# A decoder's cross attention: fp16 parts of the probabilities transposed by DMA

## The chip, the core and the metric

The kernel runs on one core of a Trainium2 chip. A core has five engines with an instruction stream each: TensorE (PE, with its weight loads shown as PEld), VectorE (DVE), ScalarE (ACT), GpSimd (POOL) and SyncE (SP, which here issues all DMA transfers). They meet only at semaphores. The metric is the device time of one execution in microseconds, least is best.

## The reference, cut to what matters

Two decoder layers over x (2 x 256 rows of 512) and a context (2 x 512 rows of 512). The change concerns the cross attention of the second layer:

```python
q = rmsnorm((x @ Wq.T).reshape(B, 256, 32, 128), qw)      # 32 query heads of 128
k = rmsnorm((ctx @ Wk.T).reshape(B, 512, 8, 128), kw)     # 8 heads of keys and values,
v = (ctx @ Wv.T).reshape(B, 512, 8, 128)                  # each used by 4 query heads
scores = einsum('bhqd,bhkd->bhqk', q, k) / sqrt(128) + mask
out = einsum('bhqk,bhkd->bhqd', softmax(scores), v)
x = layernorm(x + out.reshape(B, 256, 4096) @ Wo.T)
```

## The kernel before

Products that need more than one pass of fp32r are made of three: a tensor is split into a high part (rounded on ACT) and a low part (what is left, subtracted on DVE or POOL), and `product` issues high x low, low x high, high x high.

The kernel runs through the layers in order: the first layer (to about 75 us), projections of the second layer's self attention (to 110 us), a loop over 8 context tiles that holds the self attention and, beside it, keys and values of the cross attention (to 288 us), projection and layer norm (to 320 us), the cross attention (to 743 us), and the experts' feed forward (to the end).

The cross attention has 8 groups g (one per key and value head). A group has 8 units u: batch b = u // 4, query head j = u % 4. A unit has two halves q of 128 query rows, each against 512 keys. Groups 1 to 6 are a hardware loop. For each unit, before the change:

- PE `unit_scores`: 2 x 3 matmuls of 512 columns into banks 0 and 1.
- DVE `scores_max`: adds the mask, writes the negated scores to px and their minimum to xmx (L1494); ACT `scores_exp`: the exponential in place, with the row sums (L963).
- DVE `probs_norm`: reciprocal of each row sum (L1501) and px times it (L1503).
- PE `transpose_unit`: 8 transposes of 128 x 128 into banks 2 and 3 (L2029); ACT `probs_high` rounds them to pth (L969), DVE `probs_low` makes ptl (L1509), both from the bank.
- PE `unit_output`: 4 x 3 matmuls of 256 columns into bank 4 (L1684 to L1686); ACT `output_high`, DVE `output_low` split the result (L974, L1514).

The units are staggered by one: at step u, PE transposes unit u, makes the scores of u+1, and then the output of u. Beside them stand, spread over the steps by hand, the queries of the next group (`query_chunk` at steps 2 to 5, the ACT and DVE work of `query_square`, `query_sum`, `query_rows`, `transpose_queries`, `query_high`, `query_low`, and `query_power` on POOL), the projection of finished tiles (`project` at steps 6, 7, 0, 1, `add_projection` on DVE), and the splits of the next weights and of the next keys and values (ACT: wqh, woh, kh, vh; POOL: wql, wol, kl, vl). Wq and Wo of a group come by one 1 MB DMA each into one staging buffer, stg. In the last group there are no queries to prepare, and scores run two units ahead with banks 5 and 6 as a second pair.

The order on every engine is the order of the code, so an instruction that waits holds up all behind it.

The self attention in front already transposes its probabilities by DMA: ACT and DVE write two fp16 parts (phl), and SP issues one transpose of 768 columns per unit (L409).

## Time and profile before

| | |
|---|---|
| median of 3 runs | 784.06 us (782.31 to 785.9) |
| profiled execution, its own time | 781.6 us |
| its span in the trace | 779.8 us, 14031 instructions |
| PE busy | 711.4 us (91%) |
| DVE busy | 594.0 us (76%) |
| ACT busy | 477.5 us (61%) |
| POOL busy | 331.5 us (43%) |
| chain that ended last, by engine | PE 55%, DVE 14%, DMA 9%, ACT 9%, issue 7%, POOL 5% |

Busy times are unions of an engine's instructions; a share is of the span. A matmul's duration overlaps with the next one's, so the spacing of starts is what a matmul costs. The chain is followed back from the last instruction through whatever released each step.

### The profile page before, as it was taken

How to read it: one execution, taken by the hardware profiler on the slowest of the kernel's cores; microseconds unless marked ns; L12 is line 12 of the kernel's file. 1: busy time of each engine (PE TensorE's matmuls, PEld its weight loads, DVE VectorE, ACT ScalarE, POOL GpSimd, SP SyncE). 2: the span in 40 equal slices, each digit the busy share in tenths (PEclk: the TensorE clock that was granted, in tenths of full speed). 3: DMA queues.
4: the chain of work that ended last, by engine and by line, in shares of the span. 5: the costliest groups of instructions: out<-in, count | busy, mean ns of one | idle time of the engine just before them, and what ended most of it. 6: DMA issues, size and time to landing. Idle time of an engine off the chain costs nothing.

```text
span 779.8 us, 14031 instructions
## 1 busy us (share of the span) xinstructions
PE 711.4 (91%) x4191; PEld 579.3 (74%) x4191; DVE 594.0 (76%) x1531; ACT 477.5 (61%) x995; POOL 331.5 (43%) x322
## 2 busy tenths in 40 slices
PE   5888988888988759899999999999999999999895
PEld 2355866666666547688888888888888888888784
DVE  4778666777777637878879879789788788798866
ACT  2852347778888753677576666676665665766610
POOL 0165985555555354343344145234324341522323
PEclk9889999999999979999999999999999999999998
DMA  8720305344444551030110111011101101030101
GB/s 315 268 109 4 131 8 89 74 87 91 94 84 94 120 127 55 1 108 2 55 55 2 54 54 54 0 54 54 39 15 54 54 0 54 0 108 0 43 2 54
DMA packets 73042, 51.92 MB, mean 67 GB/s; under 512 B 52976, under 2 KB 57584, under 8 KB 73008
## 3 DMA queue, kind: packets, MB, share of 16 engines
q1 hardware_dynamic: 73008, 51.50, 23.6%
q8 instruction: 17, 0.28, 0.2%
q14 instruction: 17, 0.14, 0.1%
HBM read 37.86 MB, written 1.05 MB: 50 GB/s over the span
## 4 chain that ended last, share of the span: by engine, by line
PE 55%; DVE 14%; DMA 9%; ACT 9%; issue 7%; POOL 5%; SPq 1%; DVEq 0%; ACTq 0%; POOLq 0%
PE bank L1684 14%; PE bank L1686 14%; PE bank L1685 14%; DMA ptb<-phl 7%; PE bank L2029 7%; DVE ptl L1509 2%; DMA ctxn<-in_ctx 2%; DVE phl L1349 2%; DVE px L1494 1%; ACT wqh L826 1%; POOL wkl L503 1%; ACT px L963 1%; POOL wvl L508 1%; PE bank L1997 1%; PE bank L1707 1%
## 5 line engine op out<-in xcount | busy, mean ns | idle before, releaser
L963 ACT ACTIVATE px<-px,small 128x512 f32<-128x512 f32 x128 | 91.5, 717 | 121.8 <-DVE small L1494 121.8
L612 POOL TENSOR_TENSOR wol<-stg,woh 128x512 fp32r<-128x512 f32 x32 | 40.4, 1296 | 113.3 <-ACT woh L923 113.3
L1509 DVE TENSOR_TENSOR ptl<-bank,pth 128x512 fp32r<-128x512 f32 x128 | 82.2, 683 | 5.6 <-ACT pth L969 4.5
L627 POOL TENSOR_TENSOR small<-small,half 128x4 f32<-128x4 f32 x32 | 36.1, 1128 | 116.3 <-DVE small L1472 116.3
L1494 DVE CUSTOM_DVE_ANT_0 px<-bank,mk 128x512 f32<-128x512 f32 x128 | 82.9, 682 | 1.6 <-PE bank L1686 1.6
L1684 PE MATMUL bank<-ptl,vh 128*128 128x256 f32 x256 | 74.8, 292 | 5.6 <-DVE ptl L1509 3.7
L1685 PE MATMUL bank<-pth,vl 128*128 128x256 f32 x256 | 72.2, 282 | 0.0
L1686 PE MATMUL bank<-pth,vh 128*128 128x256 f32 x256 | 72.2, 282 | 0.0
L2029 PE MATMUL bank<-cst,px 128*128 128x128 f32 x512 | 70.4, 278 | 1.1 <-DVE px L1503 1.0
L969 ACT ACTIVATE pth<-bank 128x512 fp32r<-128x512 f32 x128 | 69.5, 596 | 1.7 <-PE bank L2029 0.9
L1503 DVE TENSOR_SCALAR px<-px,small 128x512 f32<-128x512 f32 x128 | 62.6, 489 | 4.5
L1383 DVE CUSTOM_DVE_ANT_0 rowp<-bank,bias 128x128 f32<-128x128 f32 (+1 forms) x128 | 40.6, 354 | 30.8 <-PE bank L1870 27.4
L2029 PEld LDWEIGHTS bank<-cst,px 128*128 128x128 f32 x512 | 57.4, 142 | 5.8 <-DVE px L1503 3.1
L834 ACT ACTIVATE rowp<-rowp,nrm 128x128 f32<-128x128 f32 (+1 forms) x128 | 51.9, 450 | 9.2 <-DVE nrm L1383 8.8
L1684 PE MATMUL bank<-kl,qth 128*128 128x512 f32 x128 | 56.2, 439 | 0.6 <-DVE qtl L1484 0.6
L1514 DVE TENSOR_TENSOR otl<-bank,oth 128x256 fp32r<-128x256 f32 x64 | 27.0, 421 | 38.5 <-ACT oth L974 38.1
L1684 PEld LDWEIGHTS bank<-ptl,vh 128*128 128x128 f32 x256 | 48.6, 190 | 8.7 <-issue 7.4
L1349 DVE SCALAR_TENSOR_TENSOR phl<-rowp,phl 128x384 f16<-128x384 f32 x64 | 42.4, 663 | 12.6 <-ACT phl L841 12.1
L1684 PE MATMUL bank<-wql,xth 128*128 128x512 f32 x128 | 51.1, 399 | 0.7 <-ACT yb L941 0.7
L1684 PE MATMUL bank<-wol,oth 128*128 128x512 f32 x128 | 50.4, 394 | 1.0 <-issue 1.0
L1686 PE MATMUL bank<-kh,qth 128*128 128x512 f32 x128 | 50.7, 396 | 0.0
L1685 PE MATMUL bank<-wqh,xtl 128*128 128x512 f32 x128 | 50.5, 395 | 0.0
(248 smaller groups left out, 2097.6 us busy)
## 6 DMA issues: line engine op xcount, KB each, us to landing
stg<-in_wqT SPq DMA_DIRECT2D x8, 1024.0 KB, 5.5
stg<-in_woT SPq DMA_DIRECT2D x8, 1024.0 KB, 5.2
waraw<-in_waT SPq DMA_DIRECT2D x1, 3072.0 KB, 15.4
ctxn<-in_ctx SPq DMA_DIRECT2D x2, 1024.0 KB, 13.8
ctr<-in_ctxT SPq DMA_DIRECT2D x8, 256.0 KB, 2.9
wkraw<-in_wkT SPq DMA_DIRECT2D x1, 2048.0 KB, 7.7
wvraw<-in_wvT SPq DMA_DIRECT2D x1, 2048.0 KB, 8.0
m<-in_m0T SPq DMA_DIRECT2D x2, 512.0 KB, 3.7
```

Of the source, the lines that this page charges most:

```text
L834: act.activation(r, r, ACT.Exp, scale=-1.0, bias=nrm[:, 2 * (u % 2) + q:2 * (u % 2) + q + 1])\
L963: act.activation(px[k][:], px[k][:], ACT.Exp, scale=-1.0, bias=xmx[:, k:k + 1], accum_out=xz[:, k:k + 1]).then_inc(s_exp, 1)
L969: act.activation(pth[:, :, q * P:(q + 1) * P], bank[2 + q][:].rearrange("p (k q) -> p k q", q=P), ACT.Copy).then_inc(p_high, 1)
L1349: dve.scalar_tensor_tensor(phl[:, u % 2, 1, :], r, PSCALE, phl[:, u % 2, 0, :], ALU.mult, ALU.subtract).then_inc(phl_ready, 1)
L1383: dve.tensor_tensor_reduce(rowp[:, u % 2, cols], bank[1 + u % 2][:, cols], bias[:, u // 2 % 2, cols], -1.0, 3e38, ALU.add, ALU.min, nrm[:, ...
L1494: dve.tensor_tensor_reduce(px[k][:], of[:], mk[:, q, :], -1.0, 3e38, ALU.add, ALU.min, xmx[:, k:k + 1]).then_inc(s_max, 1)
L1503: dve.tensor_scalar(px[k][:], px[k][:], xzi[:, k:k + 1], None, ALU.mult).then_inc(p_norm, 1)
L1509: dve.tensor_tensor(ptl[:, :, cols], bank[2 + q][:].rearrange("p (k q) -> p k q", q=P), pth[:, :, cols].bitcast(F32), ALU.subtract).then_i ...
L1684: pe.matmul(into, lh, rl, start=first, stop=False)
L1685: pe.matmul(into, ll, rh, start=False, stop=False)
L1686: return pe.matmul(into, lh, rh, start=False, stop=last)
L2029: ins = pe.transpose(bank[2 + q][:, n * P:(n + 1) * P], px[k][:, n * P:(n + 1) * P], ident)
```

## The change

In the cross attention, the probabilities are no longer normalised, transposed on PE and split out of a bank. ACT makes their high part in fp16 in rows (`rows_high`: px times 32768 over the row sum), DVE the low part (`rows_low`), and SP issues two DMA transposes per unit (one per half, 1024 columns of fp16: high and low part) into pt16, which `unit_output` reads. The values are two fp16 parts as well, scaled by 32768 over a bound on their size: DVE takes the largest magnitude of each context tile in the self-attention loop (`values_max`), one matmul sums it over the partitions, and `output_high` and `output_low` multiply by vback to take both scales out again. The scaled values are written once more by POOL (vsc). The freed banks 2 and 3 hold scores, so that these run two units ahead in all groups. Wq and Wo have staging buffers of their own. The order of the work on every engine is written anew. The core of the diff:

```diff
+        p16 = [x2(f"p16{n}", [P, 2, 2, S2], F16) for n in range(2)]
-        vh = x2("vh", [P, B, S2 // P, HD], F32R)
-        vl = x2("vl", [P, B, S2 // P, HD], F32R)
+        vh = x2("vh", [P, B, S2 // P, HD], F16)
+        vl = x2("vl", [P, B, S2 // P, HD], F16)
...
+            def transpose_parts(g, u):
+                for q in range(2):
+                    sp.wait_ge(r_low, g * 16 + 2 * u + q + 1)
+                    if not (isinstance(g, int) and g * 8 + u < 2):
+                        sp.sem_inc(sp_passed, 1)
+                        sp.wait_ge(a_done, g * 8 + u - 1)
+                    sp.sem_inc(sp_passed, 1)
+                    sp.dma_start_transpose(pt16[u % 2][:, q].rearrange("p a k i -> p (a k) i"),
+                                           p16[u % 2][:, q].rearrange("p a k -> p (a k)"))\
+                        .then_inc(d_px[2 * (u % 2) + q], 16)
...
             def values_low(g, b):
+                pool.wait_ge(v_scale, CT + 4)
+                pool.tensor_tensor(vsc[:, b], vf[:, b * C:(b + 1) * C, bass.ds(g * HD, HD)],
+                                   vscale.unsqueeze(2).broadcast_to([P, C, HD]), ALU.mult)\
+                    .then_inc(vx_split, 1)
+                pool.wait_ge(vx_split, g * 4 + 2 * b + 1)
                 pool.wait_ge(vx_high, g * 2 + b + 1)
-                pool.tensor_tensor(vl[:, b], vf[:, b * C:(b + 1) * C, bass.ds(g * HD, HD)],
-                                   vh[:, b].bitcast(F32), ALU.subtract).then_inc(vx_split, 1)
+                pool.tensor_tensor(vl[:, b], vsc[:, b], vh[:, b], ALU.subtract).then_inc(vx_split, 1)
...
-            def probs_high(g, u):
+            def rows_high(g, u):
+                act.wait_ge(z_inv, 2 * (g * 8 + u) + 2)
                 for q in range(2):
-                    act.wait_ge(p_psum, g * 16 + 2 * u + q + 1)
-                    act.activation(pth[:, :, q * P:(q + 1) * P], bank[2 + q][:].rearrange("p (k q) -> p k q", q=P),
-                                   ACT.Copy).then_inc(p_high, 1)
+                    k = 2 * (u % 2) + q
+                    if not (isinstance(g, int) and g * 8 + u < 2):
+                        act.wait_ge(d_px[k], 16 * (g * 4 + u // 2))
+                    act.activation(p16[u % 2][:, q, 0, :], px[k][:], ACT.Copy, scale=xzi[:, k:k + 1]).then_inc(r_high, 1)
...
+            def values_max(i):
+                dve.wait_ge(v_out, i * 2 + 2)
+                dve.tensor_reduce(vmax[:, bass.ds(i, 1)], vf[:, bass.ds(i, 1), :], AX_X, ALU.max, apply_absolute_value=True).then_inc(v_scale, 1)
...
-            def probs_norm(g, u):
+            def row_scales(g, u):
+                s = slice(2 * (u % 2), 2 * (u % 2) + 2)
+                dve.wait_ge(s_exp, g * 16 + 2 * u + 2)
+                dve.tensor_scalar(xzs[:, s], xz[:, s], 1.0 / PSCALE, None, ALU.mult).then_inc(z_inv, 1)
+                dve.wait_ge(z_inv, 2 * (g * 8 + u) + 1)
+                dve.reciprocal(xzi[:, s], xzs[:, s]).then_inc(z_inv, 1)
+
+            def rows_low(g, u):
                 for q in range(2):
                     k = 2 * (u % 2) + q
...
+                    dve.wait_ge(r_high, g * 16 + 2 * u + q + 1)
+                    dve.scalar_tensor_tensor(p16[u % 2][:, q, 1, :], px[k][:], xzi[:, k:k + 1], p16[u % 2][:, q, 0, :],
+                                             ALU.mult, ALU.subtract).then_inc(r_low, 1)
...
+                    if u < 7:
+                        row_scales(g, u + 1)
+                    elif more:
+                        row_scales(g + 1, 0)
                     if u:
                         output_low(g, u - 1)
...
-            def transpose_unit(g, u):
...
+                    if u < 6:
+                        unit_scores(g, u + 2)
+                    elif more:
+                        unit_scores(g + 1, u - 6)
                     unit_output(g, u)
```

How the rows of the instruction streams moved, at three places.

DVE in a loop group, one unit (step 3) before. The small tile is a row's sum, minimum or scale; px are the scores and probabilities, oth and otl the output's parts:

```order
L1501 RECIPROCAL small<-small 128x1
L1503 TENSOR_SCALAR px_140<-px_140,small 128x512
L1501 RECIPROCAL small<-small 128x1
L1503 TENSOR_SCALAR px_141<-px_141,small 128x512
L1513 REGISTER_ALU
L1514 TENSOR_TENSOR otl<-bank,oth 128x256
L1477 TENSOR_TENSOR yb<-yb,small 128x512
L1509 TENSOR_TENSOR ptl<-bank,pth 128x4x128 x2
```

The same in the changed kernel (step 4), p_128 being a buffer of p16 and the ISA rows with px the maxima:

```order
L1559 TENSOR_SCALAR small<-small 128x2
L1560 ISA
L1561 RECIPROCAL small<-small 128x2
L1572 SCALAR_TENSOR_TENSOR otl<-bank,small,oth 128x256
L1567 SCALAR_TENSOR_TENSOR p_128<-px_146,small,p_128 128x512
L1567 SCALAR_TENSOR_TENSOR p_128<-px_134,small,p_128 128x512
L1535 TENSOR_TENSOR yb<-yb,small 128x512
L1542 TENSOR_TENSOR qtl<-bank,qth 128x4x128
L1549 REGISTER_ALU
L1553 ISA px_144,small<-bank,mk 128x512
```

The pass of px times its scale is gone, the two ptl of a bank are replaced by two operations that read px and p16, and the query work stands between them and the maxima.

ACT in a group around the split of Wo (woh), before:

```order
L963 ACTIVATE px_132,small<-px_132,small 128x512
L920 ISA
L921 REGISTER_ALU
L923 ACTIVATE woh<-stg 128x1024 x2
L937 REGISTER_ALU
L939 REGISTER_ALU
L941 ACTIVATE yb<-bank 128x512
```

and after, with oth the output's high part and p_128 the high part of the probabilities:

```order
L993 ACTIVATE px_134,small<-px_134,small 128x512
L949 REGISTER_ALU
L951 ACTIVATE woh<-woraw 128x1024
L1006 ACTIVATE oth<-bank,small 128x256
L997 ISA
L1002 ACTIVATE p_128<-px_146,small 128x512
L1002 ACTIVATE p_128<-px_134,small 128x512
```

The two halves of woh now stand at two steps, each between a unit's exponentials and the next high parts.

POOL at the start of the cross attention, before. small is a query tile's power here:

```order
L475 TENSOR_TENSOR stat<-stat,half 128x1
L622 TENSOR_TENSOR vl<-vf,vh 128x512
L475 TENSOR_TENSOR stat<-stat,half 128x1
L622 TENSOR_TENSOR vl<-vf,vh 128x512
L627 TENSOR_TENSOR small<-small,half 128x4 x4
```

and after:

```order
L654 TENSOR_TENSOR small<-small,half 128x4 x2
L645 TENSOR_TENSOR vsc<-vf,small 128x512
L650 TENSOR_TENSOR vl<-vsc,vh 128x512
L654 TENSOR_TENSOR small<-small,half 128x4 x2
L645 TENSOR_TENSOR vsc<-vf,small 128x512
L650 TENSOR_TENSOR vl<-vsc,vh 128x512
```

The powers of the third and fourth query tile moved behind the values' first remainder.

## Rows read from the trace of the kernel before

**Rows 1.** Page, parts 1 and 5: busy times, and the self attention's maxima.
```profile
PE 711.4 (91%) x4191; PEld 579.3 (74%) x4191; DVE 594.0 (76%) x1531; ACT 477.5 (61%) x995; POOL 331.5 (43%) x322
...
L1383 DVE CUSTOM_DVE_ANT_0 rowp<-bank,bias 128x128 f32<-128x128 f32 (+1 forms) x128 | 40.6, 354 | 30.8 <-PE bank L1870 27.4
```

**Rows 2.** Busy time by stretch, one loop group: stretch, length, engines, clock, DMA.
```profile
429.10:483.24 54.14, 53.98 (x321) 47.01 (x321) 44.49 (x109) 34.85 (x77) 20.26 (x16) 1.00 0.12 39
```

**Rows 3.** Chain of waits, in the order of time: start, us, what.
```profile
374.96 1.28 PE bank L2029 x8
...
645.70 1.29 PE bank L2029 x8
```

**Rows 4.** Timeline of PE, step 0 of a group: start, us, engine, line.
```profile
483.24 1.29 PE L2029 MATMUL bank<-cst,px 128*128 128x128 f32 x8 [0.16 <-DVE px L1503]
484.28 0.47 PE L1684 MATMUL bank<-kl,qth 128*128 128x512 f32 x1
...
485.75 0.39 PE L1684 MATMUL bank<-wol,oth 128*128 128x512 f32 x1
...
488.47 0.28 PE L1684 MATMUL bank<-ptl,vh 128*128 128x256 f32 x1
...
489.90 1.04 PE L2029 MATMUL bank<-cst,px 128*128 128x128 f32 x8
```

**Rows 5.** Timeline of DVE, the same step.
```profile
485.40 1.29 DVE L1509 TENSOR_TENSOR ptl<-bank,pth 128x512 fp32r<-128x512 f32 x2
486.60 0.68 DVE L1494 CUSTOM_DVE_ANT_0 px<-bank,mk 128x512 f32<-128x512 f32 x1
...
488.18 0.17 DVE L1501 RECIPROCAL small<-small 128x1 f32<-128x1 f32 x1 [0.27 <-ACT px L963]
...
488.88 0.16 DVE L1501 RECIPROCAL small<-small 128x1 f32<-128x1 f32 x1
```

**Rows 6.** ACT: two lines' durations (ns, min/median/max), and its timeline.
```profile
L857 ACT ACTIVATE kf<-bank,nrm x16: 667/680/692, 123.6 to 287.1; 128x512 f32 x12, 128x512 f32<-128x512 f32 x4
...
L865 ACT ACTIVATE vf<-bank x16: 584/588/590, 126.4 to 287.7; 128x512 f32 x12, 128x512 f32<-128x512 f32 x4
...
483.47 0.62 ACT L928 ACTIVATE kh<-kf 128x512 fp32r x1
...
529.64 2.00 ACT L826 ACTIVATE wqh<-stg 128x1024 fp32r<-128x1024 f32 x2
```

**Rows 7.** Timelines of DVE and of POOL, operations on SBUF that meet.
```profile
518.57 0.68 DVE L1477 TENSOR_TENSOR yb<-yb,small 128x512 f32<-128x512 f32 x1
...
532.28 1.59 DVE L1477 TENSOR_TENSOR yb<-yb,small 128x512 f32<-128x512 f32 x1
...
530.77 5.50 POOL L603 TENSOR_TENSOR wql<-stg,wqh 128x512 fp32r<-128x512 f32 x4 [0.43 <-ACT wqh L826]
...
69.31 2.64 DVE L1253 SCALAR_TENSOR_TENSOR d<-d,f,rsel 128x512 f32<-128x512 f32 x2
...
65.70 5.70 POOL L481 TENSOR_TENSOR wal<-waraw,wah 128x512 fp32r<-128x512 f32 x4
```

**Rows 8.** Tile ptb and DMA issues: SP's instruction in ns, landing in us.
```profile
L409 SPq DMA_TRANSPOSE ptb<-phl x64: 1209/1212/1991, 114.8 to 283.0; - x64
...
DMA to landing us min/median/max: 2.7/2.7/6.5
...
stg<-in_wqT SPq DMA_DIRECT2D x8, 1024.0 KB, 5.5
```

**Rows 9.** By stretch: first output product's end to group 1's; last group's first to last.
```profile
327.64:381.61 53.97, 53.69 (x314) 46.55 (x313) 45.92 (x110) 35.61 (x77) 25.94 (x21) 0.97 0.18 60
707.42:742.82 35.40, 32.27 (x208) 28.20 (x206) 29.71 (x73) 21.92 (x50) 12.12 (x10) 1.00 0.08 24
```

**Rows 10.** Timeline of POOL, the third query tile's power.
```profile
318.01 1.01 POOL L627 TENSOR_TENSOR small<-small,half 128x4 f32<-128x4 f32 x1 [2.73 <-DVE small L1472]
```

**Rows 11.** The line of the keys' reduce on DVE, ns.
```profile
L1390 DVE TENSOR_REDUCE nrm<-yb x16: 672/683/687, 117.2 to 271.0; 128x4 f32<-128x512 f32 x16
```

More of the change, by code:

```diff
@@ L32 @@
 PSCALE = 32768.0
+TINY = 1e-30
 VW = 3 * D1 + 2
@@ new lines, in sp_group @@
+            def sp_group(g, more, most):
+                first = isinstance(g, int) and g == 0
+                for u in range(8):
+                    if u < 7:
+                        transpose_parts(g, u + 1)
+                    elif more:
+                        transpose_parts(g + 1, 0)
+                    if u == 2:
+                        if not first:
+                            sp.wait_ge(o_done, g * T)
+                        sp.dma_start(woraw[:], wo_g[:, bass.ds(g * J, J), :]).then_inc(d_wo, 16)
+                    if u == 6 and most:
+                        sp.wait_ge(q_done, g * T + 2 * T)
+                        sp.dma_start(wqraw[:], wq_g[:, :, bass.ds(g * D + 2 * D, D)]).then_inc(d_wq, 16)
+                    if u == 6 and more and not most:
+                        sp.wait_ge(q_done, T * G)
+                        sp.dma_start(wbraw[:], wbT.rearrange("(c p) n -> p c n", p=P)).then_inc(d_wb, 16)
@@ L607, in _, with wo_low @@
             wq_low(0)
-            def wo_low(g):
-                for j in range(J):
+            def wo_low(g, chunks):
+                for j in chunks:
                     pool.wait_ge(wo_high, g * 2 + j // 2 + 1)
-                    pool.tensor_tensor(wol[:, j, :], stg[:, j, :], woh[:, j, :].bitcast(F32), ALU.subtract)\
+                    pool.tensor_tensor(wol[:, j, :], woraw[:, j, :], woh[:, j, :].bitcast(F32), ALU.subtract)\
                         .then_inc(wo_split, 1)
@@ L1415, in dve_body @@
                         key_rows(u // 2 - 1)
+                    if u == 6 and not first:
+                        values_max(i - 1)
                     if u == 7:
@@ L1530, in _ @@
             query_rows(2, 0)
-            probs_norm(0, 0)
+            query_sum(3, 1)
+            row_scales(0, 0)
+            query_rows(3, 1)
+            rows_low(0, 0)
             scores_max(0, 1)
@@ L1968, in _ @@
                 ins.then_inc(gemm_done, 1)
+                if t == 0:
+                    pe.wait_ge(v_scale, CT + 2)
+                    pe.matmul(bank[6][:, 0:1], oneb[:], vbound, start=True, stop=True).then_inc(v_summed, 1)
                 if t + 2 < T:
@@ L2021, in transpose_unit @@
[L2021 to L2030 removed]
+                    product(bank[2 * (u % 2) + q][:], qth[:, b, j, cols], qtl[:, b, j, cols], kh[:, b, :], kl[:, b, :],
+                            True, True).then_inc(s_done, 1)
```

326 lines of the change are left out of this document (144 added, 182 removed).

## The prediction

> **What bounds it now.** I read the page first, then the cross-attention loop by stretches, then one group instruction by instruction. By the page, PE is busy for 91% of the span and DVE for 76% [rows 1]. The stretch view of one loop group is sharper: PE is busy for 53.98 of 54.14 us at full granted clock, DVE for 44.49, ACT for 34.85, POOL for 20.26, with DMA at 0.12 [rows 2]. The chain of waits runs through PE in every group and repeats each 54.15 us (five periods between its two rows, 374.96 to 645.70) [rows 3]. So a group costs what PE's program costs. The profiled execution took 781.6 us (span 779.8); the median of the runs is 784.06. I sum against the former and add the difference to the median.
>
> **PE's part.** A matmul of 512 columns starts every 0.227 us (485.75 to 488.47 is twelve), one of 256 columns every 0.119 (488.47 to 489.90 is twelve). Eight transposes hold PE for 1.04 us after a wait and for 0.79 otherwise, and the first score product behind them is 0.08 late [rows 4]. The change takes away the 64 transposes of probabilities in a group: 8 x (0.8 to 1.0 + 0.08), about 7.5 us. The 96 output products keep their count; in fp16 I give them 0.113 instead of 0.119 (at 512 columns a column costs 0.44 ns, so 256 cannot be much under 0.113), 0.6 us a group. Bounds: 0 if fp16 gains nothing, 1.1 if it went below that by as much again. PE's program becomes about 54.15 - 7.5 - 0.6 - 0.5 (small waits) = 45.5 us. If PE stayed the bound, eight groups would give back some 65 us.
>
> **DVE and ACT's part.** I don't think it stays the bound. In the new order DVE runs, for each unit: row_scales(u+1), output_low, rows_low(u+1), query work, scores_max(u+2), and then row_scales(u+2) at once. That one needs both exponentials of u+2, which need both maxima. So DVE, ACT, DVE, ACT, DVE stand in line, once per unit, however many banks there are. Piece by piece: from the first maximum's start to the end of the second exponential is 2.28 us (486.60 to 488.88; the old order needs only the first exponential at 488.18) [rows 5]. The two small operations take 0.17 each with 0.03 between, then rows_high on ACT. That has a scale from memory; such a copy out of a bank takes 680 ns (L857), without one 588 (L865), so I add 0.10 to the 0.62 of kh: 0.72, first result 1.16 us after row_scales began [rows 6]. rows_low is two SBUF operands and 512 columns, 0.60 per start like its neighbours (485.40 to 486.60 is two) [rows 5]. Sum: 2.28 + 1.16 + 1.20 = 4.65 us a unit, 37.2 a group.
>
> On it come, a group: four query_rows and four query_low at 0.60, 4.8 us, since they stand between rows_low and the maxima (query_sum and add_projection lie in the wait for the exponentials). Then what ACT does between exp(u+2) and rows_high(u+2): the half woh at units 3 and 4 (0.95 each by the pair of 2.00 [rows 6], less 0.15 of slack: 0.8 each), kh and both wqh at unit 7 (2.3), two vh and one kh (0.4 each): together 5.1. That is 47.1, already over PE's 45.5.
>
> **Collisions with POOL.** query_rows takes 0.68 when POOL is idle and 1.59 while POOL works on wql (530.77 to 536.27); a pair of two-input operations at 69.31 takes 2.64 beside the wal stream, against 1.29 for a pair that reads a bank [rows 5, 7]. The pair removed (ptl) read a bank; the pair added (rows_low) reads SBUF twice. And POOL's weight remainders start exactly when ACT has made a high part, which in the new order is just ahead of rows_high. I count: unit 0 against wql 1.5, units 1 and 2 against vl and kl 0.4 each, units 4 and 5 against wol 1.3 each, unit 6 against the new vsc 1.1, unit 7 against vl 0.4: 6.4 us. Least 0, most 16 pairs at 1.35, 21.6; I take the sum by places, because each place has a named partner. The loop is then 53.5 us against 54.15: 0.65 less, or 4 us over the six looped groups.
>
> The Trainium skill (SBUF — State Buffer, "SBUF: two separate sides") calls the port pair of DVE and GpSimd an exclusive lock, held for a whole instruction by whichever starts first. The 1.59 and 2.64 agree with waiting for an instruction's end. By that rule a rows_low that starts first costs DVE nothing and holds POOL back instead; at units 6 and 2 that would take some 1 us off the group, 8 us off the whole.
>
> **DMA's part.** The old transposes (768 columns of fp16) hold SP for 1.21 us each and land after 2.7 [rows 8]. A new one has 8 blocks of 128 where the old had 6, so I scale: 1.6 us of SP and 3.5 to 3.8 to landing, two a unit. From the first rows_low to both landed is then 5.4 us. The output product that needs them stands more than a whole unit (6.7 us) later on PE, so they are hidden in the loop, also behind a 1 MB weight load, which lands in 5.5 us and is issued twice a group on the same queue [rows 8]. SP itself: 3.2 of 6.7 us a unit. DMA costs nothing in the loop (0 to 1 us a group), and its latency in full where nothing covers it, at the start and at the end.
>
> **The start.** Before, the first output product ends at 327.64, where the first stretch of [rows 9] begins. The new order puts query_power(2) on POOL behind values_low(0,0), which waits for ACT's vh, which now stands behind the third query's square. The row at 318.01 shows when that power ran [rows 10]; I get 325.1. Then query_rows(2), query_sum(3), row_scales(0,0), POOL's next power and query_rows(3) stand ahead of rows_low(0,0) on DVE: 330.7, or 331.4 with POOL's vsc in the way. Issue and landing 5.4, the product 1.44: 338.3. That is 10.7 us late (4 if ACT is earlier than I think, 13 at most). Group 0 took 53.97 us from there [rows 9]; by the chain it takes about 51.3 (it has no wol early on). Net 8.
>
> **The last group.** It took 35.40 us from first to last output product [rows 9]; PE has no query chunks there, so the old order was already on such a chain. The new one: units of 5.9, 5.3, 4.7, 4.7, then 6.9 and 7.3 (woh half and wbh on ACT, wol and wbl on POOL), and 9.2 for the last with its landing, less the 4.7 before the first product: 39.3. 4 us more (0 to 7). Behind it the raraw load is issued only after the last transpose and ACT waits for it ahead of the last output_high: 1 us (0 to 2).
>
> **Self-attention.** Eight reduces of 1024 columns are added on DVE. L1390 takes 683 ns for 512, so I take 1.2 us each, 9.6 in all as the upper bound. They stand where DVE idles; L1383 has 27.4 us of idle, most of it behind the score products, over 64 units [rows 1, 11]. I take 1 us. The scale of the values (one reduce, one matmul of one column, three small operations) lies beside the projection of 2.7 us a tile: nothing; without that cover 1 us.
>
> **Sum.** +8 start, -4 loop, +4 last group, +1 load, +1 self-attention: +10 us. 781.6 becomes 791.6, and for the median 784.06 + 10 = 794.
>
> **Rivals.**
> A. The forecast, DVE and ACT's chain at 52 to 56 us a group: 785 to 810. Chance 0.58.
> B. The other side: the same chain, but the collisions mostly miss (POOL drifts to where DVE reads banks), 47.5 us a group. It decides once the six places cost less than 4 us in sum. 8 x (53.5 - 47.5) = 48 less: 746. If half of them miss, 770. For it: POOL is busy for only 20.26 of 54.14 us [rows 2], and ptl never suffered. Against: the partners are released by the very instructions that stand ahead. Chance 0.20.
> C. PE stays the bound at 45.5: 8 x 8 = 64 less, 730. It needs ACT and DVE to overlap where the order forbids it. Chance 0.08.
> D. The transposes come late: if one holds SP or the rings for 3 us (the slowest old one landed in 6.5 us [rows 8]), SP alone takes 6 us a unit, and every weight load adds to it: 57 us a group, 794 + 28 = 822. For it: all data goes through one queue, whose share is 0.12 now [rows 2] and rises with 16 blocks a unit. Chance 0.14.
>
> A change of 0.5% (4 us) is about what a measurement of this kernel can tell from none. Below 780.1 are B, C and a thin edge of A: 0.28. From 780.1 to 788: 0.13, out of A. Above: 0.59. The range goes from 760 (into B) to 814; A alone has 785 to 810.
>
> **What would show it.** In the profile after, PE no longer busy throughout a group but with idle time ahead of score products or outputs, and the chain of waits through px, exponentials and rows_low: A or B. rows_low with a median near 0.68 and a maximum near 1.6 to 2: A; a mean under 0.8: B. The period between groups is the test: 53.5 for A, 47.5 for B, 45.5 for C, and PE waiting for the DMA of pt16 in all groups for D. The first output product should end near 338. If rows_high takes 0.6, the forecast is 1 us a group too long; if the small operations need more than 0.2 each, it is too short.

## The result and the profile after

The changed kernel takes 825.45 us (median of 4 runs, 822.79 to 826.98) against 784.98 for the kernel before: 1.051 times as long, 95% interval 1.046 to 1.056. I had forecast 794, with a range up to 814: the direction is right, the size is wrong by 31 us. In the table of experiments f2 alone has slow executions, two of six (761.7 and 761.3 us), and its median and ratio leave them out. The profiled execution of after has a span of 825.0 us, 45.2 more than before.

The page of after, parts 1, 2 and 5 (engine busy us, share, instructions; granted clock in 40 slices; lines):

```profile
PE 676.9 (82%) x3680; PEld 514.8 (62%) x3680; DVE 595.3 (72%) x1416; ACT 500.9 (61%) x995; POOL 351.0 (43%) x338
...
PEclk9979989999999879799999998998998998999898
...
L1567 DVE SCALAR_TENSOR_TENSOR p<-px,small,p 128x512 f16<-128x512 f32 x128 | 129.1, 1048 | 12.6 <-ACT p L1002 6.9
L1553 DVE CUSTOM_DVE_ANT_0 px<-bank,mk 128x512 f32<-128x512 f32 x128 | 84.7, 685 | 28.0 <-PE bank L1739 27.1
L1737 PE MATMUL bank<-wol,oth 128*128 128x512 f32 x128 | 60.1, 470 | 39.1 <-DVE otl L1572 26.6
```

PE lost 34.5 us of work against [rows 1] and the kernel still became longer: PE now stands idle, and L1737 with wol and oth (the projection's first product) has a new wait of 26.6 us for otl, the low part of the output. The same view by stretch, of after (length, engines, clock, DMA share and GB/s): group 0, one looped group, the last group.

```profile
345.69:402.52 56.83, 45.74 (x245) 35.42 (x243) 43.19 (x91) 37.44 (x78) 24.84 (x20) 0.97 0.53 117
487.90:545.82 57.92, 49.17 (x258) 38.56 (x257) 43.69 (x92) 37.87 (x77) 22.73 (x19) 0.94 0.50 109
747.12:787.88 40.76, 29.02 (x150) 21.77 (x150) 27.02 (x61) 23.35 (x49) 12.30 (x9) 0.92 0.54 119
```

Against [rows 2] a looped group has 57.92 us instead of 54.14. No engine is busy throughout: PE has 49.17, DVE 43.69. The clock of 1.00 has become 0.94, so part of those 49.17 is the same work, done slower.

Where the 45.2 us of the span are, by the ends of the first and last output products (345.69, 402.52, 747.12, 787.88 against 327.64, 381.61, 707.42, 742.82 of [rows 9]):

| | before | after | difference | forecast |
|---|---|---|---|---|
| to the end of the first output product | 327.64 | 345.69 | +18.0 | +10.7, and 1 for self-attention |
| group 0 | 53.97 | 56.83 | +2.9 | -2.7 |
| groups 1 to 6 | 325.8 | 344.6 | +18.8 | -4 |
| last group | 35.40 | 40.76 | +5.4 | +4 |
| the rest | 37.0 | 37.1 | +0.1 | +1 |

The largest part of the miss is in the looped groups. The direction is right for the whole only: the loop, which was to gain 4 us, lost 18.8. The time from row_scales of one unit to that of the next (starts of L1559) gives the length of every step; step 0 goes from the scales of unit 1 to those of unit 2. I set it beside the forecast, whose terms fall on the steps so by the kernel's order: 4.65 everywhere, 0.6 for each piece of query work, the extras of ACT where DVE meets them, and the collisions. The row of after is one looped group, whose step 0 begins at 506.54.

| us by step | 0 | 1 | 2 | 3 | 4 | 5 | 6 | 7 | sum |
|---|---|---|---|---|---|---|---|---|---|
| forecast | 8.45 | 5.45 | 5.45 | 5.25 | 7.95 | 7.95 | 6.95 | 6.05 | 53.5 |
| after | 12.08 | 5.95 | 5.47 | 5.48 | 8.39 | 7.92 | 6.53 | 6.13 | 57.9 |

Seven steps agree within 0.5 us. Step 0 is 3.6 us longer than forecast (11.2 to 12.2 us in groups 1 to 6, and 9.25 in the last). Its timeline on DVE, in after:

```profile
506.54 0.17 DVE L1559 TENSOR_SCALAR small<-small 128x2 f32<-128x2 f32 x1 [0.38 <-ACT px L993]
...
509.92 3.23 DVE L1567 SCALAR_TENSOR_TENSOR p<-px,small,p 128x512 f16<-128x512 f32 x2
516.33 0.69 DVE L1553 CUSTOM_DVE_ANT_0 px<-bank,mk 128x512 f32<-128x512 f32 x1 [3.17 <-PE bank L1739]
...
518.62 0.17 DVE L1559 TENSOR_SCALAR small<-small 128x2 f32<-128x2 f32 x1 [0.31 <-ACT px L993]
```

DVE is done with rows_low at 513.15 and waits 3.17 us for the scores of unit 2. ACT, DVE's otl and PE in the same stretch:

```profile
506.41 0.61 ACT L956 ACTIVATE kh<-kf 128x512 fp32r x1
506.93 1.99 ACT L855 ACTIVATE wqh<-wqraw 128x1024 fp32r<-128x1024 f32 x2
508.82 0.45 ACT L1006 ACTIVATE oth<-bank,small 128x256 fp32r<-128x256 f32 x1
...
509.31 0.48 DVE L1572 SCALAR_TENSOR_TENSOR otl<-bank,small,oth 128x256 fp32r<-128x256 f32 x1 [2.40 <-ACT oth L1006]
...
505.59 0.27 PE L1739 MATMUL bank<-ptb,vh 128*128 128x256 f16 x1
509.93 0.79 PE L1737 MATMUL bank<-wol,oth 128*128 128x512 f32 x1 [4.07 <-DVE otl L1572]
510.51 0.63 PE L1738 MATMUL bank<-woh,otl 128*128 128x512 f32 x1
...
514.78 0.58 PE L1739 MATMUL bank<-woh,oth 128*128 128x512 f32 x1
515.20 0.40 PE L1737 MATMUL bank<-kl,qth 128*128 128x512 f32 x1
```

The last unit's output product is finished at 505.86. ACT makes its high part only at 508.82, since kh and the two wqh stand ahead of it. DVE's low part follows, and PE's projection of tile 2, which reads it, starts at 509.93 after 4.07 us of idle. From there to the first score product are 5.27 us for 12 matmuls, 0.427 apart behind the first, where 0.227 is usual [rows 4]. Only then come the scores for which DVE waits. The stretch view of PE's work behind the wait, its clock in the third column from the right:

```profile
509.93:515.36 5.43, 5.43 (x13) 4.28 (x14) 3.23 (x2) 0.57 (x1) 5.36 (x4) 0.52 0.41 77
```

A granted clock of 0.52 is, but for the last moment, the level of 1.2 GHz. In the group of [rows 2], where PE does not rest, the clock was 1.00, the level of 2.4 GHz. How much of step 0 lies at the lower level differs from one execution to another. The kernel of e5, which has the same cross attention, took 11.24 us for step 0 of one group, at a mean clock of 0.85 where the step above had 0.72:

```profile
566.98:578.22 11.24, 7.55 (x31) 5.79 (x32) 6.04 (x10) 5.51 (x11) 8.11 (x6) 0.85 0.30 57
```

### The profile page after: what moved, and what is told of

Read it like the earlier page. It is cut to its first block, busy times and chain, and to the rows that moved or that the text cites. A ratio compares the mean times of both kernels' runs of the same rounds, so it can differ in the third digit from the quotient of the medians.

```text
span 825.0 us, 13426 instructions
## 1 busy us (share of the span) xinstructions
PE 676.9 (82%) x3680; PEld 514.8 (62%) x3680; DVE 595.3 (72%) x1416; ACT 500.9 (61%) x995; POOL 351.0 (43%) x338
## 3 DMA queue, kind: packets, MB, share of 16 engines
HBM read 37.86 MB, written 1.05 MB: 47 GB/s over the span
## 4 chain that ended last, share of the span: by engine, by line
PE 39%; DVE 19%; ACT 14%; DMA 11%; issue 10%; POOL 5%; SPq 1%; DVEq 1%; ACTq 1%; POOLq 0%
PE bank L1737 11%; PE bank L1739 10%; PE bank L1738 10%; DMA ptb<-phl 7%; DVE p L1567 4%; ACT px L993 3%; PE bank L1760 3%; DVE px L1553 3%; ACT p L1002 2%; DVE qtl L1542 2%; DVE phl L1382 1%; DVE yb L1535 1%; DMA woraw<-in_woT 1%; POOL wkl L526 1%; SPq L446 1%
## 5 line engine op out<-in xcount | busy, mean ns | idle before, releaser
L1567 DVE SCALAR_TENSOR_TENSOR p<-px,small,p 128x512 f16<-128x512 f32 x128 | 129.1, 1048 | 12.6 <-ACT p L1002 6.9
L1737 PE MATMUL bank<-wol,oth 128*128 128x512 f32 x128 | 60.1, 470 | 39.1 <-DVE otl L1572 26.6
L1002 ACT ACTIVATE p<-px,small 128x512 f16<-128x512 f32 x128 | 84.9, 712 | 7.0 <-DVE small L1561 6.1
L1572 DVE SCALAR_TENSOR_TENSOR otl<-bank,small,oth 128x256 fp32r<-128x256 f32 x64 | 31.0, 484 | 48.1 <-ACT oth L1006 48.1
L1737 PEld LDWEIGHTS bank<-wol,oth 128*128 128x128 f32 x128 | 27.8, 217 | 50.2 <-issue 41.4
L635 POOL TENSOR_TENSOR wol<-woraw,woh 128x512 fp32r<-128x512 f32 x32 | 46.7, 1482 | 23.5 <-ACT woh L951 22.8
L1739 PE MATMUL bank<-woh,oth 128*128 128x512 f32 x128 | 56.5, 441 | 0.0
L1738 PE MATMUL bank<-woh,otl 128*128 128x512 f32 x128 | 56.3, 440 | 0.0
L1737 PE MATMUL bank<-wql,xth 128*128 128x512 f32 x128 | 53.4, 417 | 0.7 <-ACT yb L971 0.7
L1737 PE MATMUL bank<-kl,qth 128*128 128x512 f32 x128 | 51.8, 404 | 0.8 <-DVE qtl L1542 0.8
L1382 DVE SCALAR_TENSOR_TENSOR phl<-rowp,phl 128x384 f16<-128x384 f32 x64 | 42.4, 662 | 12.8 <-ACT phl L870 12.2
L870 ACT ACTIVATE phl<-rowp 128x384 f16<-128x384 f32 x64 | 33.5, 524 | 28.9 <-DMA ptb<-phl 26.1
L1738 PE MATMUL bank<-kh,qtl 128*128 128x512 f32 x128 | 50.6, 395 | 0.0
L1739 PE MATMUL bank<-wqh,xth 128*128 128x512 f32 x128 | 50.4, 394 | 0.0
```

What stands on the lines that cost most here:

```text
L635: pool.tensor_tensor(wol[:, j, :], woraw[:, j, :], woh[:, j, :].bitcast(F32), ALU.subtract)\
L870: act.activation(phl[:, u % 2, 0, :], rowp[:, u % 2, :], ACT.Copy, scale=PSCALE).then_inc(ph_high, 1)
L1002: act.activation(p16[u % 2][:, q, 0, :], px[k][:], ACT.Copy, scale=xzi[:, k:k + 1]).then_inc(r_high, 1)
L1382: dve.scalar_tensor_tensor(phl[:, u % 2, 1, :], r, PSCALE, phl[:, u % 2, 0, :], ALU.mult, ALU.subtract).then_inc(phl_ready, 1)
L1567: dve.scalar_tensor_tensor(p16[u % 2][:, q, 1, :], px[k][:], xzi[:, k:k + 1], p16[u % 2][:, q, 0, :], ALU.mult, ALU.subtract).then_inc(r_l ...
L1737: pe.matmul(into, lh, rl, start=first, stop=False)
```

## Experiments

The theory after the first look (T1): the chain kh, wqh, output_high, output_low, project, scores costs step 0 the 3.6 us. Its rivals: POOL's collisions with rows_low carry the extra time (T2), or the DMA transposes do (T3). Each experiment is the changed kernel with the edit shown. Ratios are to the kernel before on the same chip; there it took 784.1 to 785.2 us, so that medians from different chips can be set beside each other to about 1 us.

| | median us | ratio, 95% interval | step 0 | a group |
|---|---|---|---|---|
| after | 825.45 | 1.051 (1.046 to 1.056) | 12.10 | 57.8 |
| e1 wq behind | 800.3 | 1.019 (1.013 to 1.024) | 7.23 | 54.6 |
| e2 scores first | 801.1 | 1.021 (1.016 to 1.027) | 8.82 | 54.7 |
| e3 POOL short | 802.1 | 1.023 (1.018 to 1.028) | 11.25 | 55.1 |
| e4 power first | 820.6 | 1.047 (1.042 to 1.053) | 11.22 | 57.9 |
| e5 small reduce | 825.3 | 1.049 (1.042 to 1.056) | 11.17 | 57.9 |
| f1 filled wait | 811.6 | 1.034 (1.029 to 1.038) | 9.60 | 55.7 |
| e6 three moves | 788.4 | 1.005 (1.002 to 1.008) | 5.69 | 52.4 |
| e7 maxima first | 855.4 | 1.091 (1.085 to 1.097) | 6.01 | 61.7 |
| e8 all moves | 854.4 | 1.088 (1.082 to 1.094) | 6.01 | 61.7 |
| e9 head and maxima | 774.2 | 0.985 (0.980 to 0.990) | 7.23 | 51.2 |
| e10 head only | 779.9 | 0.993 (0.991 to 0.996) | 5.69 | 51.6 |
| e11 low, then maxima | 762.6 | 0.971 (0.965 to 0.976) | 6.28 | 48.7 |
| e13 Wo early | 773.3 | 0.981 (0.973 to 0.989) | 7.23 | 50.2 |
| f2 low, maxima, Wo | 754.9 | 0.961 (0.956 to 0.965) | 6.28 | 48.5 |

The step and group columns come from the row_scales starts of each profiled execution: the median of step 0 and the mean length over groups 1 to 6. Some groups have a further stretch at the lower clock, at other places from one execution to the next, which makes a step some 1.6 us longer (step 7 takes 7.7 us instead of 6.1 in three of six groups of e4 and in two of e1, e5).

**e1, kh and wqh behind the high parts.**

```diff
                     elif more:
                         rows_high(g + 1, 0)
+                    if u == 0 and not first:
+                        keys_high(g, 1)
+                        if more:
+                            wq_high_parts(g + 1)
...
-                    if more and u == 7:
-                        keys_high(g + 1, 1)
-                    if most and u == 7:
-                        wq_high_parts(g + 2)
```

> ACT's kh and two wqh of step 7 stand behind the high parts of the next group's unit 1, so behind output_high of the last unit. Theory T1 (they hold output_low of the last unit back, PE waits 4.1 us for it ahead of the projection of tile 2, its clock falls to the lower level, and the scores of unit 2 come late): the slot of step 0 shrinks from 12.1 us to 7.5 to 9, PE's wait for otl goes, the granted clock of a group rises from 0.94 to about 1.0; seven places, 22 to 32 us less, about 798. Rival T2 (the collisions of rows_low with POOL carry the extra time, the wait at step 0 only takes up slack that rows_low's 3.2 us there would cost anyway): under 7 us less, 819 or more. Rival T3 (the transposes by DMA are late): no change, 825.

25 us less. Step 0 falls to 7.23, and in the looped group of the row below the clock is 1.00. Step 1 grows from 5.95 to 6.90, as wql now runs later beside it (the pair of rows_low there takes 3.11 us). One part of the theory missed: PE's wait for otl did not go, it fell from 4.1 us a group to about 1.65, and behind waits of that size the clock mostly stayed at 1.00 (four groups of six). The stretch view of e1, one group, and its page on the projection's first product:

```profile
546.95:601.35 54.40, 46.77 (x257) 36.80 (x257) 43.30 (x92) 37.75 (x77) 22.13 (x18) 1.00 0.54 116
...
L1737 PE MATMUL bank<-wol,oth 128*128 128x512 f32 x128 | 54.8, 428 | 24.4 <-DVE otl L1572 11.6
```

**e2, the scores ahead of the projection.**

```diff
-                    if u < 2 and not first:
-                        project(g * T - 2 + u, 2 + u, g - 1)
                     if more and 2 <= u < 6:
                         query_chunk(g * T + T + u - 2, u - 2, range(C), g + 1)
...
                         unit_scores(g + 1, u - 6)
+                    if u < 2 and not first:
+                        project(g * T - 2 + u, 2 + u, g - 1)
                     unit_output(g, u)
```

> On PE, at steps 0 and 1, the scores two units ahead stand before the projection instead of behind it; nothing else is moved. T1: scores of unit 2 no longer hang on the last unit's low part; DVE's wait of 3.2 us ahead of the maxima of unit 2 goes, and the slot of step 0 becomes 9; the projection is as late as before and its clock as low, which may push the first output product by 1 to 2 us. 7 x 2 to 3 = 14 to 22 us less, 803 to 811. T2: under 7 us less. T3: no change.

24 us less, 2 more than the upper end expected. Here the wait for otl is still there (16.0 us in all at L1737 with wol and oth, 26.6 in after), but the scores no longer stand behind it. e1 and e2 cut the same chain at different places, and either is worth 24 to 25 us, where T2 allowed under 7 and T3 nothing: T1 holds, and T2 and T3 fall for the wait of step 0. The page's line in e2:

```profile
L1737 PE MATMUL bank<-wol,oth 128*128 128x512 f32 x128 | 56.7, 443 | 27.3 <-DVE otl L1572 16.0
```

**f1, the wait filled.** 16 matmuls more on PE, nothing else moved.

```diff
+                    if u == 0 and not first:
+                        pe.wait_ge(o_added, g * T - 2)
+                        for _ in range(16):
+                            pe.matmul(bank[7][:], qth[:, 0, 0, 0:P], qth[:, 0, 0:2, :].rearrange("p j s -> p (j s)"),
+                                      start=True, stop=True)
                     if u < 2 and not first:
                         project(g * T - 2 + u, 2 + u, g - 1)
```

> The changed kernel, with 16 extra matmuls of 512 columns on PE (3.6 us, into the projection's bank, whose first product then starts anew) in the wait of step 0 ahead of the projection of tile 2. Theory T1 with the clock (the 4.1 us of idle makes the clock fall, and the 12 matmuls behind take 5.3 us instead of 2.7): the wait stays, the clock of the group rises to 1.00, step 0 falls from 12.1 to 9.3, seven times: 805 or so. Rival: the matmuls behind the wait are slow for another reason (their operands, just written): step 0 stays at 12 and the time at 825; or the extra matmuls come on top: 835 and more.

PE does more and the kernel is 14 us faster. PE's and DVE's timeline in f1, and in the second fence the stretch view of a group:

```profile
502.52 3.94 PE L2122 MATMUL bank<-qth 128*128 128x512 f32 x16 [0.35 <-DVE xr L1578]
506.30 0.39 PE L1737 MATMUL bank<-wol,oth 128*128 128x512 f32 x1
506.52 0.39 PE L1738 MATMUL bank<-woh,otl 128*128 128x512 f32 x1
...
506.24 3.33 DVE L1567 SCALAR_TENSOR_TENSOR p<-px,small,p 128x512 f16<-128x512 f32 x2
510.13 0.69 DVE L1553 CUSTOM_DVE_ANT_0 px<-bank,mk 128x512 f32<-128x512 f32 x1 [0.57 <-PE bank L1739]
```

```profile
487.60:543.00 55.40, 50.40 (x272) 39.77 (x272) 43.89 (x93) 37.90 (x76) 22.84 (x18) 1.00 0.52 114
```

The projection's matmuls are 0.227 us apart again, the clock of the group is 1.00, and step 0 falls from 12.08 to 9.60. So 2.5 of the 3.6 us in the profile of after were the clock, which fell with PE idle and stayed up with the wait filled; against the 11.2 of e5, the same code with less of the step at the lower clock, it is 1.6. What is left over the forecast's 8.45 is 1.1: DVE still waits 0.57 us for the scores, and the pair of rows_low beside wql takes 3.33 us where I had 2.7. So at full clock the path through PE is only 0.6 us longer than DVE's own. The kernel gave 13.8 us, about what six looped groups give (12.0 to 9.6 on average, 14 us). In the last group the fill gave nothing (9.51 against 9.25), and step 7 of group 6 had a fall of the clock of its own (7.71 us at 0.78).

**e3, POOL without the weights' low parts.** wql and wol are made for 4 of 512 columns, and PE reads wqh and woh in their place, so the result is not that of the reference. The line of wql is shown; that of wol and PE's two calls are changed likewise.

```diff
-                    pool.tensor_tensor(wql[:, c, :], wqraw[:, c, :], wqh[:, c, :].bitcast(F32), ALU.subtract)\
+                    pool.tensor_tensor(wql[:, c, 0:4], wqraw[:, c, 0:4], wqh[:, c, 0:4].bitcast(F32), ALU.subtract)\
```

> POOL's low parts of Wq and Wo in the cross attention are cut to 4 of 512 columns an operation, and PE reads the high parts in their place (same number of matmuls): POOL works for about 7 us a group instead of 22.7. T1: only steps 4 and 5 (rows_low pairs of 2.6 us beside wol) shorten, by 1.1 each, step 0's pair of 3.2 lies in the wait for PE: 2.2 x 8 = 18 us less, about 807, and step 0's slot stays near 12. T2: all of rows_low's excess over 0.68 goes and all of it was on the path, 16 x 0.39 = 6 us a group, 45 to 50 us less, about 778. T3: no change.

23 us less, 5 more than T1 gave and half of T2. Steps 4 and 5 fall from 8.0 to 8.4 and 7.92 to 7.1 to 7.7 and 6.73, together 2.1 us a group on average, T1's size. Step 0 stays above 11, although rows_low there no longer meets wql. A group is 2.7 us shorter on average in groups 1 to 6, 3.4 in group 0 and 3.2 in the last. The rest of the 5 us is in part not POOL: in the last group 1.6 of the 3.2 are its step 0 (7.66 for 9.25), which e4 and e5 show as well at a clock of 1.00. Of group 0, 1.05 is step 1, where rows_low met wql in after. L1567 in e3, in ns (min/median/max):

```profile
L1567 DVE SCALAR_TENSOR_TENSOR p<-px,small,p x128: 736/750/1767, 334.1 to 755.8; 128x512 f16<-128x512 f32 x128
```

The mean is 830 ns against 1048. Undisturbed the operation takes 0.75, not the 0.60 to 0.68 that I had given it.

**e4, powers ahead of the values on POOL at the start.**

```diff
-            values_low(0, 0)
             query_power(2, 0)
             query_power(3, 1)
+            values_low(0, 0)
             values_low(0, 1)
```

> POOL makes the powers of the third and fourth query tile before the values' parts of batch 0, as in the kernel before. The start was foreseen to be late by this order. T1: the first output product comes 4 to 7 us earlier than 343.9, total 4 to 6 us less, about 820. Rival (the start is late because the transposes by DMA lie ahead of the first output product, whatever POOL does): under 1.5 us less.

4.9 us less, as expected. In its one profile the first row_scales starts 9.7 us earlier, at 324.75 against 334.43, which looked as if half were lost later. It isn't: the seven profiles with the old start have 330.16 to 335.35 (mean 332.6), the eight with this one 324.75 to 330.40 (mean 327.7). The difference of the means is 4.9. One profile at the start is uncertain by 5 us.

**e5, the reduces for the values' bound on 64 of 1024 columns,** so that the bound is over a part of the values.

```diff
-                dve.tensor_reduce(vmax[:, bass.ds(i, 1)], vf[:, bass.ds(i, 1), :], AX_X, ALU.max, apply_absolute_value=True).then_inc(v_scale, 1)
+                dve.tensor_reduce(vmax[:, bass.ds(i, 1)], vf[:, bass.ds(i, 1), 0:64], AX_X, ALU.max, apply_absolute_value=True).then_inc(v_scale, 1)
```

> The eight reduces for the values' bound in the self attention read 64 columns instead of 1024 (so the bound is over part of the values). From the end of the first layer to the last context tile's scores the changed kernel took 213.6 us against 211.6 before. Theory T1: that is the reduces in part, 2 us come back, about 823. Rival: the reduces lie in DVE's idle time and the 2 us are the scatter of the clock in the early part: within 0.5 us of 825, and the stretch stays near 213.

No difference. The executions scatter from 820.4 to 828.2, so the times alone could not tell T1's 823 from 825; but from the end of the first layer to the first query's low part both profiles take 249.4 us. The rival was right: the reduces cost nothing that can be measured.

**e6, the moves of e1, e2 and e4 together.**

> The three moves together: wq behind the high parts, scores ahead of the projection, powers ahead of the values. T1: the first two both act on step 0 (12.1 us; 7.2 and 8.8 by one each), so they don't add up: step 0 becomes 6 to 7, step 1 about 5.5 to 6.9, a group 52.5 to 54 us; with the start's 4 us less about 793. If each had a cause of its own and they added up, 825 - 25 - 24 - 5 = 771.

788.4: better than the 793 expected, far from additive. Step 0 is 5.69, the clock 1.00 in four of six looped groups. This is the kernel before within 0.5% (1.005, interval 1.002 to 1.008). The change costs nothing any more, and PE is busy for only 46.55 of 52.17 us:

```profile
485.63:537.80 52.17, 46.55 (x257) 36.74 (x257) 42.90 (x92) 37.77 (x77) 22.89 (x18) 1.00 0.56 121
```

If what bounds it is the serial chain of the prediction, a shorter chain must be faster. The next runs try that.

**e7, the maxima behind the scales** (on e2), **and e8** (with e1's and e4's moves too).

```diff
                     elif more:
                         row_scales(g + 1, 0)
+                    if u < 6:
+                        scores_max(g, u + 2)
+                    elif more:
+                        scores_max(g + 1, u - 6)
                     if u:
                         output_low(g, u - 1)
```

(with the same four lines taken away behind query_low)

> As e2 (scores ahead of the projection), and on DVE the maxima of unit u+2 stand directly behind the scales of u+1, ahead of output_low and rows_low of u+1, so that they run while ACT makes the high parts, and the exponentials run while DVE makes the low parts. Theory T1 (what bounds a unit is the serial chain maxima, exponentials, scales, high parts, low parts over DVE and ACT): quiet steps of 5.4 us fall to PE's 5.3 or less in the last group (4.77 to 4.0), steps with query work of 8 and 6.5 fall by 1 to 2 us; a group about 50 instead of 54.7, total 801 - 37 = 764. Rival T4 (DVE's own busy time with its collisions bounds the steps, not the chain): a group stays over 53, 790 or more.

> e7 with e1's and e4's moves as well. T1: another 1 to 3 us a group and 4 us at the start: 745 to 760. T4: 785 or more.

T1 was wrong by some 90 us in both: 855 and 854, slower than after by 30 us. T4 had allowed 785 or 790 and more, but its reason was not the cause: DVE was not busy, it waited. The page's line of the maxima in e7 says for what:

```profile
L1553 DVE CUSTOM_DVE_ANT_0 px<-bank,mk 128x512 f32<-128x512 f32 x128 | 87.1, 691 | 159.9 <-PE bank L1739 159.6
```

I had moved the reader of the scores ahead and left the scores where they were. PE makes them behind the transposes of queries, the query chunk and the last output product, which waits for output_low, which now waits behind the maxima: a loop over DVE and PE. The steps take 5.4 to 8.8 us.

**e9, e8 with the scores at the head of PE's step; e10, the same on e6,** with DVE's order as in after.

```diff
+                    if u < 6:
+                        unit_scores(g, u + 2)
+                    elif more:
+                        unit_scores(g + 1, u - 6)
                     if more and u >= 4:
                         transpose_queries(g * T + T + u - 4, u % 2)
```

(with the same lines taken away ahead of unit_output)

> e8 with PE's scores of unit u+2 at the head of the step, ahead of the transposes of queries, the query chunk and the projection. In e7 DVE waited 160 us for the scores ahead of the maxima: they stood behind the output product that waits for output_low, which stands behind the maxima. Theory T1 (the serial chain over DVE and ACT, if its input is there, is shortened by the earlier maxima): quiet steps 4 to 4.8 us, steps with query work 6.5 to 7, a group 47 to 51, total 745 to 770. Rival T4 (DVE with its collisions bounds): a group 52 or more, 785 or more. Rival T5 (the loop through output_low binds whatever stands first on PE): a group stays at 60, 850.

> e6 with PE's scores at the head of every step; DVE's order is that of the changed kernel. T1: DVE waits for PE ahead of the maxima only 0.2 to 0.6 us a group in e6, so nothing changes: 785 to 790. Rival: the query chunk in front of the scores costs the quiet steps 0.5 us each: 770 to 780.

e9 is faster than both kernels (0.985), at 4 us above the range of T1, with looped groups of 49.9 to 51.8. e10 was to change nothing by T1 and gave 8.5 us, the rival's size, though not at the rival's steps: step 4 is 0.2 to 1.3 shorter than in e6 and step 7 0.2, while step 2 is 0.4 longer. The trace has a reason for step 4 that neither theory named: there ACT waits for the load of Wo ahead of woh, 0.3 to 1.2 us in each looped group of e6 and not at all in those of e10. Some of the 8.5 us is chance: e6's group 0 and group 5 each hold a step 7 at the lower clock (7.5 and 7.7 us) and e10's do not.

**e11, e9 with output_low ahead of the maxima.**

```diff
-                    if u < 6:
-                        scores_max(g, u + 2)
-                    elif more:
-                        scores_max(g + 1, u - 6)
                     if u:
                         output_low(g, u - 1)
                     elif not first:
                         output_low(g - 1, 7)
+                    if u < 6:
+                        scores_max(g, u + 2)
+                    elif more:
+                        scores_max(g + 1, u - 6)
```

> e9 with output_low of unit u-1 ahead of the maxima of u+2. T1: PE's output products are released 1.4 us earlier, DVE waits for ACT's oth a little: within 8 us of e9. T5 (the loop through output_low binds): clearly faster than e9, by 20 us or more.

11.7 us less than e9, between the two. Against e10, which has the old place of the maxima and else the same, it is 17 us: the serial chain bound the kernel and can be overlapped. Steps 4 to 6, with the most query work, fall from 8.0, 7.9 and 6.5 to 6.8, 6.6 and 5.1.

**e13, e9 with the load of Wo at step 1; f2, the same on e11.**

```diff
-                    if u == 2:
+                    if u == 1:
                         if not first:
                             sp.wait_ge(o_done, g * T)
```

> e9 with the load of Wo issued one step earlier on SP. In e1 ACT's woh waited for this load in most groups, some 0.3 to 1 us each. Rival T3 (the DMA queue with its load and transposes is part of the path): 4 to 10 us less than e9. T1 (ACT has slack there): within 3 us of e9.

> e11 with Wo's load one step earlier as in e13. T1: e11 holds PE at 47.9 of 50 us, so there is little left: step 4 loses 0.3 us where woh waited, 757 to 763. T3 (the load is part of the path): 755 or less.

On e9 1.0 us less, nothing that can be told from the times. In the profiles ACT no longer waits for the load, and step 4 of the looped groups falls from 6.86 to 6.44 us on average. On e11 the median is 7.7 us less and the ratio 0.961 (interval 0.956 to 0.965) against 0.971 (0.965 to 0.976); four executions between 748.8 and 758.0 don't decide between T1's 757 to 763 and T3's 755 or less. By the profiles the load is worth about 3 us. In the last group of e11 ACT waited 4.60 us for it, in f2 not at all, and step 4 falls from 9.15 to 7.05; in the looped groups step 4 loses 0.2 on average. Another 1.6 us is chance: step 2 of group 0 takes 7.56 instead of 9.17, but e9 has 7.44 and e13 9.03 there, against the order that the load would give. It is the clock; e11 first, then f2:

```profile
348.29:357.46 9.17, 9.17 (x44) 7.32 (x42) 4.39 (x12) 4.82 (x11) 1.72 (x2) 0.81 0.68 116
...
348.30:355.86 7.56, 7.56 (x43) 6.14 (x42) 4.26 (x12) 4.83 (x11) 1.75 (x2) 1.00 0.82 209
```

In f2, the fastest kernel here, PE is the bound again: it is busy for 46.38 of 48.37 us of a looped group, and the chain of waits runs through its matmuls for 81% of it.

```profile
526.21:574.58 48.37, 46.38 (x260) 36.77 (x258) 41.66 (x93) 37.74 (x76) 22.81 (x18) 1.00 0.60 127
```

## Why the prediction was wrong

**The step that failed: PE's part.** I worked out PE's program as a sum (45.5 us a group) and DVE and ACT's as a chain (53.5), and took the larger. PE's sum was 1 us short: 46.4 to 46.6 us busy at full clock in e6 and f2. The step that failed is to take the larger of the two as the length of a group, with PE's waits for DVE at nothing. I charged kh and the two wqh (2.3 us at unit 7) only to rows_high, which stands behind them on ACT. output_high stands behind them too, and from it hangs output_low, the projection, and by PE's order the scores. That second path through the same delay is longer than DVE's own work: step 0 took 12.08 instead of 8.45, with 3.17 us of DVE waiting for scores. e1 (most of the delay taken away) brought step 0 to 7.23, and e2 (the path cut on PE) to 8.82, without a wait of DVE for scores. Rows of before could have shown it: each wait of `project` and each line behind it on PE had to be followed, as was done for rows_low.

**The clock was no term at all, and it is the larger part.** [rows 2] showed 1.00 for a group in which PE never rests. I forecast that PE would rest for 8 us a group and charged every matmul at 0.227 without asking whether that holds. f1 puts 2.5 us of step 0 on it (1.6 against e5), and leaves 0.57 us of DVE's wait to the path itself. Rests as such did not do it: in the groups shown of e1 and e6 PE was idle for 7.6 and 5.6 us in smaller pieces, at a clock of 1.00. Behind the one wait of 4.07 us the clock was down.

**The terms that held.** The chain of 4.65 us a unit: 4.77 in the last group, where no queries stand in it. First maximum to the scales behind the exponentials: 2.29 (516.33 to 518.62 above) for 2.28. rows_high 0.711 (0.72 forecast). Output products 0.11 us apart (0.113 forecast). The sum over seven steps: 45.9 against 45.1. The SP part of a transpose was too dear (1.23 us instead of 1.6; landing 3.1 instead of 3.5 to 3.8), which changed nothing: in the looped groups PE has no wait for a transposed tile. Rival D falls, although its 57 us a group and 822 in all are the numbers nearest to the measured ones: that is luck, its mechanism did not occur.

**Collisions.** The places were right, the sizes roughly: in after the pairs beside wol took 2.60 and 2.61 us, beside vsc 1.97, beside vl 1.52, beside kl 1.69, beside wql 3.23; quiet ones 1.42 to 1.45, not 1.20. Over 1.20 the pairs beside POOL cost 6.7 us a group, for 6.4 forecast, so the sum held. Its upper bound in the prediction was wrong: a group has 8 pairs of rows_low, not 16, and 8 at 1.35 are 10.8 us, not 21.6. Neither the sum nor the range used it. Of the signs, the maximum holds (1.78) and the median does not (0.856 instead of 0.68): rows_low itself is dearer than its neighbours, 0.74 at least. By e3 the weights' low parts cost about 2.1 us a looped group on the path at steps 4 and 5, where I had 2.6; the 1.5 at step 0 were hidden by the wait. The 1 us that I had set against these by the Trainium skill (SBUF — State Buffer, "SBUF: two separate sides": whoever starts first holds the pair) did not come at step 6: there vsc starts at 494.78 and rows_low at 495.06, so POOL was first, and the pair took 0.5 us over a quiet one. That agrees with the rule; my order of the two did not.

**The start.** Counted from the first query's low part (316.44 before, 323.38 after) the end of the first output product was to come at 21.9 us and came at 22.3: the step holds, and e4 gives 4.9 us of it back. That point itself came 6.9 us late, where I had 1. 2 us are there by the end of the first layer (73.94 against 71.95), ahead of anything changed; the profiles of the same code end it between 70.7 and 74.9. From there to the low part it took 249.4 us instead of 244.5, in other kernels with that code 245.9 to 249.4. The reduces are not it (e5: 249.4). After showed a clock of 0.50 at 287.51 to 294.52 where before had 0.75 at the same work. The profiles fit the clock in part: over this part of the kernel it was 0.965 in before, e1 and e4, which took 244.5, 245.9 and 246.4, and 0.945 in after, e5, e6 and e11, which took 247.0 to 249.4. Whether the clock is all of it stays open; no run tried it.

**The last group** took 40.76 against 39.3 forecast. Its first step had the same wait (9.25 between row_scales where the one behind has 6.03; e4 and e5, at a clock of 1.00 there, have 7.66), mostly before its first output product. The chain of waits of after shows what I had not counted inside it:

```profile
758.40 5.64 DMA woraw<-in_woT
764.08 0.94 issue
765.02 0.61 ACT wbh L1072
```

The load of Wo stands on SP behind the transposes of unit 3 and holds ACT in the last group, where the steps are short: by 0.92 us here and by 4.60 in e11. With the load one step earlier (f2) ACT has no such wait.

**Rivals.** A was the right kind (DVE and ACT's chain in seven of eight steps), outside its own range of 785 to 810 and of 52 to 56 us a group. B falls, as the collisions cost what was forecast, and C, as no group came near 45.5 us. (C's gain had been given as some 65 us in the part on PE; 8 x (54.15 - 45.5) is 69.) That no rival had a wait of PE for DVE in it is the fault of the set: a late output_low was in none.

## What to carry to other kernels

When an engine stops being the bound, its waits become part of the forecast: for every instruction put ahead of others on one engine, follow all that stand behind it, each with its own chain to the other engines, and price each chain, not only the one under study. An engine that was never idle before may run slower once it waits: look at the granted clock behind the longest single wait. Here filling a 4 us wait with useless matmuls made the kernel 14 us faster, while groups with as much idle time in smaller pieces (e1) kept a clock of 1.00. A consumer moved ahead gains only if its producer moves too: e7 lost 54 us against e2, and with the scores moved to the head of the step, the high and low parts ordered by who waits (f2), the same change that cost 5% brings 4%.

## What the runs showed of the hardware

- After 4.07 us of idle PE ran at a granted clock of 0.52 over the next 5.43 us, 12 matmuls of 512 columns 0.427 us apart. With 3.94 us of matmuls in that gap (f1) it stayed at 1.00. Behind a wait of about 1.65 us (e1) it was 1.00 over the group in four of six.
- A DMA transpose of 8 blocks of 128x128 in fp16 held SP for 1.23 us, one of 6 blocks 1.21 [rows 8]: between these two, SP's time hardly depends on the number of blocks. Issue to landing took 3.1 us (median) for 8 blocks and 2.7 for 6.
- scalar_tensor_tensor from two fp32 tiles in SBUF to fp16, 512 columns, took 0.74 to 0.75 us undisturbed; the maxima and query_low, which read a bank, 0.68 to 0.69.
